# Edge mask of 0 and -1 in place of negated copies, and biases added by a one-row product

## What was changed

`edge` holds -1 where there is an edge and 0 elsewhere. The product of `edge` then takes the columns of `w_hi` and `w_lo` themselves; the copies `y_hi` and `y_lo`, `make_y` and their semaphore are gone, and the sums wait for `w_hi` and `w_lo`. VectorE makes `g` by `logical_and` in place of `min`, and `n` by `add` in place of `subtract`. In the output projection each block of 128 tokens gets a third product, of one row: ones by `bias_all`. GpSimd no longer adds the biases to `x`, VectorE no longer takes them off `beta`, and the residual waits for the load of `x` itself.

```diff
-            def add_biases(g, i):
-                if g == 0:
-                    pool.wait_ge(s_bias, 1)
-                pool.wait_ge(s_xk[g % 2], DMA * (g // 2 + 1))
-                add_to_x(g, bias_all, i).then_inc(s_xb, 1)
...
-            def make_y(r):
-
-                _, kh, place_h = W_PIECES[r]
-                q = 2 * place_h + kh
-                tiles = slice(PT * kh, PT * kh + PT, 2 if q < WIDE_ALL else 1)
-                at = slice(y_at(q, 0), y_at(q, PT - 1) + 1)
-                pool.wait_ge(s_wh, r + 1)
-                nc.gpsimd.tensor_scalar(y_hi[:, at, :], w_hi[:, place_h, tiles, DV:DX], -1.0, 0.0,
-                                        ALU.mult, ALU.add).then_inc(s_yp, 1)
-                pool.wait_ge(s_wlo, r + 1)
-                nc.gpsimd.tensor_scalar(y_lo[:, at, :], w_lo[:, place_h, tiles, DV:DX], -1.0, 0.0,
-                                        ALU.mult, ALU.add).then_inc(s_yp, 1)
...
                 pe.wait_ge(s_tt, copies_until("T1" if kind == "Wo" else "T2", g))
+                if kind == "Wo":
+                    pe.wait_ge(s_bias, 1)
...
-                                            start=(f == 0), stop=(f == FT - 1))
+                                            start=(f == 0), stop=(f == FT - 1 and kind != "Wo"))
+                    if kind == "Wo" and f == FT - 1:
+                        last = nc.tensor.matmul(o[:, t * F:t * F + F], ones[0:1, :], bias_all[0:1, :],
+                                                start=False, stop=True)
...
                 if jt % PT == 0:
-                    pe.wait_ge(s_yp, 2 * r + 2)
+                    pe.wait_ge(s_wh, r + 1)
+                    pe.wait_ge(s_wlo, r + 1)
...
+                    rest = edge[:, jt, (t0 + t) * P:(t0 + t + 1) * P] if both else n_bufs[:, made % 4, tok]
+                    for w in (w_hi, w_lo):
+                        last = nc.tensor.matmul(o[:, DV:DX], rest, w[:, h, jt, DV:DX],
+                                                start=False, stop=False, skip_group_check=True)
...
-                                        0.0, None, ALU.not_equal).then_inc(s_edge, 1)
+                                        0.0, 1.0, ALU.is_equal, ALU.subtract).then_inc(s_edge, 1)
...
-                dve.wait_ge(s_bias, 1)
-                nc.vector.tensor_tensor(beta_all[:, :], beta_all[:, :], bias_all[:, :],
-                                        ALU.subtract).then_inc(s_diff, 1)
...
-                                        2 * CLIP, -CLIP, ALU.mult, ALU.add).then_inc(s_ch, 1)
+                                        -2 * CLIP, -CLIP, ALU.mult, ALU.add).then_inc(s_ch, 1)
...
-                dve.wait_ge(s_xb, 2 * g + i + 1)
+                dve.wait_ge(s_xk[g % 2], DMA * (g // 2 + 1))
...
                 nc.vector.tensor_tensor(g_bufs[:, m % 4, 0:n * P], step_bufs[:, m % 4, 0:n * P], there,
-                                        ALU.min).then_inc(s_g, 1)
+                                        ALU.logical_and).then_inc(s_g, 1)
...
-                                            ALU.subtract).then_inc(s_n, 1)
+                                            ALU.add).then_inc(s_n, 1)
```

More of the change, by code:

```diff
@@ L53 @@
 PT = NT // 2
-WIDE = PT // 2
-WIDE_ALL = PIECES // 2
-Y_TILES = WIDE_ALL * WIDE + (PIECES - WIDE_ALL) * PT
 DMA = 16
@@ L98, in narrow_before @@
     return sum(not wide(p, jt) for p, jt in SEQ[:m])
-def y_at(q, jt):
-    return q * WIDE + jt % PT // 2 if q < WIDE_ALL else WIDE_ALL * WIDE + (q - WIDE_ALL) * PT + jt % PT
 def side_jobs():
@@ L225, in build @@
                  "parts": 1024, "ctx": 2048}
-        sizes1 = {"w_hi": H * NT * DX // 2, "w_lo": H * NT * DX // 2, "y_hi": Y_TILES * DV // 2,
-                  "y_lo": Y_TILES * DV // 2, "steps": 2 * HALF, "g": 2 * HALF, "n": 2 * HALF,
+        sizes1 = {"w_hi": H * NT * DX // 2, "w_lo": H * NT * DX // 2, "steps": 2 * HALF, "g": 2 * HALF, "n": 2 * HALF,
                   "ctx1": NT * F, "prod_b": PT * DX}
@@ L256, in build @@
         w_lo = place["w_lo"].bitcast(F16).rearrange("p (h t d) -> p h t d", h=H, t=NT)
-        y_hi = place["y_hi"].bitcast(BF16).rearrange("p (t d) -> p t d", d=DV)
-        y_lo = place["y_lo"].bitcast(F16).rearrange("p (t d) -> p t d", d=DV)
         step_bufs = place["steps"].bitcast(BF16).rearrange("p (u n) -> p u n", u=4)
@@ L306, in build @@
         s_bias = sem("biases_made")
-        s_diff = sem("beta_less_biases")
         s_wa = sem("wa_made")
         s_tt = sem("turned_copied")
-        s_xb = sem("biases_added")
         s_beta = sem("beta_added")
@@ L335, in build @@
         s_wlo = sem("w_low_made")
-        s_yp = sem("y_made")
         s_st = sem("steps_made")
@@ L539, in add_to_x @@
                                                row[:, :].unsqueeze(1).to_broadcast([P, 2, F]), ALU.add)
-            def add_biases(g, i):
-                if g == 0:
-                    pool.wait_ge(s_bias, 1)
-                pool.wait_ge(s_xk[g % 2], DMA * (g // 2 + 1))
-                add_to_x(g, bias_all, i).then_inc(s_xb, 1)
             def add_beta(g, i):
-                if g == 0:
-                    pool.wait_ge(s_diff, 1)
                 pool.wait_ge(s_rs, 2 * g + i + 1)
@@ L590, in _ @@
                     low0(k)
-                if u in (30, 31) and g < NG - 1:
-                    add_biases(g, u - 30)
                 if g >= 1 and u in (15, 27):
@@ L602, in _ @@
                     ones_of_wh(g - 2)
-            for i in range(2):
-                add_biases(NG - 1, i)
             def products(r):
@@ L650, in _ @@
                     norm_factors(GT, s_ln2)
-                make_y(r)
                 if r == 0:
@@ L834, in sums1 @@
                 h = W_PIECES[r][2]
-                q, made = 2 * h + jt // PT, narrow_before(m)
+                made = narrow_before(m)
                 both = wide(p, jt)
                 if jt % PT == 0:
-                    pe.wait_ge(s_yp, 2 * r + 2)
+                    pe.wait_ge(s_wh, r + 1)
+                    pe.wait_ge(s_wlo, r + 1)
                 pe.wait_ge(s_g, m + 1)
```

## The computation

```python
# layer 0: masked attention, 4 heads of 64, softmax within each chunk of 256 keys
scores = clip(q @ k.T / 8, -10, 10);  scores = where(mask == 0, -10, scores)
ctx = sum over chunks of softmax(scores in the chunk) @ v
out = ctx @ Wo.T + bo + x
x = layernorm(x + (layernorm(out) * gamma + beta))
# layer 1: graph attention, 4 heads of 64
Wh = x @ W                                  # per node and head
e[i, j] = leaky_relu(s_src[i] + s_dst[j], 0.2)
alpha = softmax over j of where(adj != 0, e, -inf)
x = layernorm(x + elu(alpha @ Wh))
```

## The kernel as it stood

| engine | busy us | share of the span | instructions |
|---|---|---|---|
| TensorE, matmul | 515.4 | 84% | 9166 |
| TensorE, weight load | 425.8 | 69% | 9166 |
| VectorE | 511.6 | 83% | 904 |
| ScalarE | 450.1 | 73% | 907 |
| GpSimd | 346.9 | 56% | 246 |

### One profiled run, no edit

The page is one execution under the profiler, slowest core; times in us unless marked ns, Lnnn a source line. Parts: engine busy times, 40 slices in busy tenths (PEclk is TensorE's granted clock), DMA queues, the critical chain, the costliest instruction groups (busy, mean ns, idle before and its releaser), DMA issues.

```text
span 616.0 us, 21533 instructions; the slowest of 8 cores (600.7 to 616.0 us)
## 1 busy us (share of the span) xinstructions
PE 515.4 (84%) x9166; PEld 425.8 (69%) x9166; DVE 511.6 (83%) x904; ACT 450.1 (73%) x907; POOL 346.9 (56%) x246
## 2 busy tenths in 40 slices
PE   4799798799778898988998886889777779997992
PEld 3577576567555666665786565788777679997992
DVE  1488789888989999899899983846999999996874
ACT  1387676688788987869977884457976678895694
POOL 0266455676988978889788985622755550000102
PEclk9899999999999999999999988879998998997997
DMA  7543725231223231232321005010130361310013
GB/s 187 136 89 99 161 78 137 60 116 36 70 71 104 75 99 37 72 98 78 104 64 42 3 1 103 3 36 2 31 43 3 37 156 19 38 23 17 4 38 102
DMA packets 32191, 41.13 MB, mean 67 GB/s; under 512 B 2592, under 2 KB 20704, under 8 KB 32096
## 3 DMA queue, kind: packets, MB, share of 16 engines
q1 hardware_dynamic: 31120, 38.97, 26.2%
q10 hardware_dynamic: 976, 0.79, 0.5%
HBM read 29.23 MB, written 4.23 MB: 54 GB/s over the span
## 4 chain that ended last, share of the span: by engine, by line
PE 33%; DVE 25%; ACT 17%; issue 13%; DMA 6%; SPq 3%; POOL 2%; DVEq 0%; ACTq 0%; POOLq 0%
PE ps L851 10%; DVE room L1293 8%; ACT room L936 6%; PE ps L804 6%; DVE room L1348 5%; PE ps L785 5%; PE ps L856 4%; ACT ps L970 4%; DMA room<-room 4%; ACT room L1022 2%; PE ps L686 2%; PE ps L728 2%; PE ps L860 2%; DVE room L1318 2%; DMA adj_in<-a_scratch 2%
## 5 line engine op out<-in xcount | busy, mean ns | idle before, releaser
L532 POOL TENSOR_TENSOR room<-room 128x1024 f16<-128x1024 f32 x112 | 219.5, 1969 | 96.5 <-ACT room L936 91.1
L936 ACT ACTIVATE room<-room,consts 128x1024 f32<-128x1024 f32 x128 | 148.2, 1157 | 66.8 <-DVE room L1293 65.9
L851 PE MATMUL ps<-room 128*128 128x130 bf16 (+3 forms) x2048 | 173.4, 216 | 27.5 <-DVE room L1348 14.5
L804 PEld LDWEIGHTS ps<-room 128*128 128x128 bf16 (+1 forms) x4096 | 139.3, 99 | 62.7 <-issue 43.6
L804 PE MATMUL ps<-room 128*128 128x65 bf16 (+1 forms) x4096 | 146.5, 195 | 32.3 <-DVE room L1318 26.9
L1022 ACT ACTIVATE room<-adj_in,b_step 128x1024 bf16<-128x1024 f32 (+1 forms) x144 | 142.0, 1043 | 40.3 <-DVE room L1348 34.1
L1293 DVE SCALAR_TENSOR_TENSOR room<-ps,clip_hi 128x1024 f32<-128x1024 f32 x128 | 154.8, 1210 | 11.3 <-PE ps L785 10.4
L851 PEld LDWEIGHTS ps<-room 128*128 128x128 bf16 x2048 | 132.4, 100 | 32.6 <-DVE room L1348 16.8
L785 PE MATMUL ps<-room 128*128 128x512 f16 x512 | 133.2, 383 | 10.4 <-DMA room<-room 10.4
L856 PE MATMUL ps<-room,edge 128*128 128x65 bf16 x1376 | 129.2, 197 | 3.1 <-issue 3.1
L1348 DVE TENSOR_TENSOR room<-room,edge 128x1024 bf16<-128x1024 bf16 (+1 forms) x144 | 106.6, 774 | 19.2 <-ACT room L1022 11.0
(11 more groups left out here) (125 smaller groups left out, 521.8 us busy)
## 6 DMA issues: line engine op xcount, KB each, us to landing
adj_in<-adjT SPq DMA_DIRECT2D x32, 512.0 KB, 3.9
room<-room SPq DMA_DIRECT2D x32, 128.0 KB, 2.4
adj_in<-a_scratch SPq DMA_DIRECT2D x8, 512.0 KB, 8.6
room<-room SPq DMA_DIRECT2D x32, 64.0 KB, 2.1
xk<-x SPq DMA_DIRECT2D x4, 512.0 KB, 4.2
x_scratch<-xk SPq DMA_DIRECT2D x4, 512.0 KB, 3.5
xt_wh<-x_scratch SPq DMA_DIRECT2D x1, 2048.0 KB, 10.9
xt_wh<-xT SPq DMA_DIRECT2D x3, 512.0 KB, 6.2
```

Source lines behind the costliest of these rows:

```text
L532: nc.gpsimd.tensor_tensor(probs_lo[:, k % LOWS, :, :], probs[:, k % PROBS, :, :], probs_hi[:, k % PROBS, :, :], ALU.subtract).then_inc(s_l ...
L804: last = nc.tensor.matmul(ps[:, 4 + k % 2, t * DV:t * DV + width], p[:, slot, j, t * P:t * P + P], v[:, c, h, j, :], start=(j == 0 and t = ...
L851: last = nc.tensor.matmul(o[:, 0:DX if both else DV], g_bufs[:, m % 4, tok], w[:, h, jt, 0:DX if both else DV], start=first, stop=False, s ...
L936: nc.scalar.activation(probs[:, k % PROBS, :, :], probs[:, k % PROBS, :, :], ACT.Exp, scale=0.125, bias=consts[:, 0:1]).then_inc(s_e0, 1)
```

## Expected

VectorE was taken to bound layer 1 from 440 to 490 us, no single engine layer 0. Terms -3 - 1 + 1.5 - 1.5 = -4 us gave 607.0 us, range 602.5 to 611.3.

## Timing with the edit

| kernel | median us | lowest to highest |
|---|---|---|
| before | 610.66 | 609.69 to 611.7 |
| after | 621.52 | 620.18 to 624.16 |

A forecast was written before the change was run, and what follows sets the result against it.

The forecast's parts named there:

- TensorE waits there often, so I count a third.: Layer 0's three groups: one-row products cost TensorE 5.5 us, of which a third, about 1.5 us, lengthens the time.
- The size of a product: One-row products on TensorE: 0.23 us a record, two records a product; four more products cost 1.8 us a group.
- the last group's products run while the sums wait for a load: Last group's one-row products on TensorE: they run during a wait for a load; no cost was counted.
- the additions gone from GpSimd: Ends of layer 0's groups: additions no longer delay GpSimd's low halves, giving back about 1.5 us.
- Masks that no longer overlap a negation: Layer 1, where VectorE bounds: six pieces without their pairs of negations gain 2 to 6 us, say 3.
- the start of layer 1: Sums of the third piece no longer wait 1.1 us for the negated copies: about 1 us gained.
- The way to slower that was named: VectorE's 144 masks: logical_and at half min's rate adds up to 106.6 us, time about 645 us; chance of slower 0.14.

The follow-up runs named there:

- bias half alone: The kernel before with the one-row products and without GpSimd's additions of the biases; edges of 0 and 1 and negated copies stay: ratio 1.0181.
- the edge half: The kernel before with edges of 0 and -1, no negated copies and logical_and; biases stay with GpSimd, no one-row products: ratio 0.992.

## Looking back

### Why the prediction was wrong

**The main cause.** The sixteen one-row products cost 2.7% of the time (about 16 us; 1.8 to 3.6%), against a gain of 1.2% (about 7 us) from all the rest of the change: without them the kernel takes 0.9884 of the time before, with them 1.0153. About half of the cost is TensorE's time inside layer 0, and about half is the slowest core's loss to half clock between the layers.

**The step that failed first: "TensorE waits there often, so I count a third."** The prediction put four products at 1.8 us a group and 1.5 us of 5.5 us on the path, because TensorE was seen waiting elsewhere in layer 0. But in the four units that carry the projection TensorE waits once, 0.84 us ahead of the first product, and then runs without a gap, and a unit grew from 2.69 to 3.43 us. The stretch of a group that holds the projection, from one GpSimd instruction of the layer norms to another, takes 46.53 us without products and 49.46 us with them: 2.93 us a group, about four times what a unit grew, so all of it is on the path: 8.8 us for the three groups, if the first of them, which these instructions do not bound, costs the same as the two measured. With products in these groups alone the kernel lost 1.37% against none, or 8.4 us of 611, and the mean span of its eight cores 8.8 us. A mean over a stage was used where the stretch itself could be read.

**The size of a product.** The prediction took 0.46 us for one (two records of 0.23 us, from products of 128 rows in a run). The stretch above gives 2.93 / 4 = 0.73 us for one row. Made on all 128 rows instead, with which the stretch takes 48.26 us, the same product takes (48.26 - 46.53) / 4 = 0.43 us, as estimated: the price was right for the wrong kind of product. The extra 0.3 us goes with gaps of 0.33 us ahead of the one-row weight load and behind it. The Trainium skill, "TensorEngine Tiling (Array Packing)", Key Properties, says that changing the tiling mode drains the engine; the trace agrees in kind, with these gaps, though no run here shows that the mode is what changes.

**The step that failed second: "the last group's products run while the sums wait for a load", so they cost nothing.** As time on the path this is right on a core at full clock: the stretch between the layers that holds the last group's projection (from the sixth to the eighth set of layer-norm factors) takes 34.5 us on core 4 after the change, and 33.9 to 38.9 us on the cores before. But the price was on the clock. With one-row products in the last group, a stretch of 13.7 to 17.1 us at 1.2 GHz lies across the projection on 15 of 24 traced cores (the change, its bias half alone, and the products in the last group alone). Those 15 cores take 42.9 us in the mean between the two sets of factors, the other nine 35.3 us. In the five kernels without one-row products there, no half-clock stretch over 6.8 us is found on any of the 40 cores. Products in the last group alone cost 1.26% against none, or 7.7 us. With all sixteen products on 128 rows there is no such stretch, and the ratio to before is 0.9999. That it is the one row, and not the mere presence of a product there, is shown by that run; whether the clock answers to the empty rows or to the gaps that come with them was not told apart, and why nine cores were spared is open. The slowest core sets the time, so half of the cores are more than enough.

**The clock and the busy time.** The profile calls TensorE busy for 15.00 of 15.00 us where it granted 0.50 (core 2, 380 to 395 us). The Trainium skill, "TensorE: Matmul & The Clock Gate", Part 1, lets the clock follow how busy the engine has been. The trace does not bear that out if the profile's busy time is what is meant; but the ends of matmuls in the profile are modelled, and no run here shows what the clock follows.

**What held.** The gains were near their size: 4 us from the edge half were forecast, 0.8% (4.9 us; 2.2 to 7.6) were measured with that half alone, and the additions gone from GpSimd give 0.6 us a group where 0.5 us was allowed. The places were off, so in part this is luck. Masks that no longer overlap a negation were to give 3 us, but the masks are busy 137.2 us in the mean of the cores without the negations and 137.8 us with them. A likely reason, seen in the timeline and not tested: GpSimd starts its next products where the negations were, and a mask beside one of those took 1.44 us, where one beside a negation had taken 0.99 us. The stretch of the later pieces shortened by about 1.3 us and the start of layer 1 by about 2.3 us (forecast: 1 us).

**The way to slower that was named did not happen.** logical_and takes 746 ns a mask, min took 774 ns. The chance given to slower rested on the wrong mechanism.

### What to carry to other kernels

An instruction moved to another engine is priced from that engine's timeline in the very units where it lands, not from the engine's idle share of the stage; here there was hardly a gap. A product of one row is not a cheap product: here it took 0.73 us where the same sum on all 128 rows took 0.43 us. Work taken off one engine is a gain for another only if nothing else moves up into its place. Where the slowest of eight cores is the metric, look at the granted clock of every core around a new stretch of TensorE work, since a loss on half of them is a loss on the time.

### What the runs showed of the hardware that was not expected

- A one-row float32 product has 0.33 us of empty time ahead of its weight load and again behind it; on 128 rows neither gap is there.
- Between the layers the granted clock stayed at 1.2 GHz for 13.7 to 17.1 us, through a run of float32 products with one-row products between them, on 15 of 24 cores, and for no more than 6.8 us at a time on the other nine with the same instructions; with 128-row products in the same places it was 6.8 us at most. A block of the projection took 3.12 us at 1.2 GHz and 1.65 us at 2.4 GHz.
- A mask on VectorE by logical_and with -1 takes what min with 1 takes (746 and 774 ns).
- A mask of 128x1024 that takes 0.69 us with GpSimd idle took 0.99 us beside one of GpSimd's negations and 1.44 us beside one of its products.
